# The recurrence's fp32 state written to SBUF instead of a PSUM bank

## What was changed

The first of the two tanh of a step writes its four fp32 columns to an SBUF tile, `state`, and VectorE's difference reads them there. The bank HF stays, with its few uses ahead of the recurrence and behind it. Operations, their number and their order are the same.

```diff
@@ -102,6 +102,7 @@
         h_lo = [sb(f"h_lo{i}", [P, P], fp16) for i in range(2)]
         h_near = [sb(f"h_near{i}", [P, P], fp16) for i in range(2)]
         xi16 = sb("xi16", [P, P], fp16)
+        state = sb("state", [P, P])
 
 
         F = {}
@@ -443,7 +444,7 @@
                 cols = slice(BATCH * k, BATCH * k + BATCH)
                 if not (r == 0 and k == 0):
                     act.wait_ge(z_ready, r * STEPS + k)
-                nc.scalar.activation(HF[:, cols], Z[par][:, cols], ACT.Tanh).then_inc(h_ready, 1)
+                nc.scalar.activation(state[:, cols], Z[par][:, cols], ACT.Tanh).then_inc(h_ready, 1)
                 nc.scalar.activation(h_near[par][:, cols], Z[par][:, cols], ACT.Tanh).then_inc(near_ready, 1)
 
             def foresee(r, par, k):
@@ -557,7 +558,7 @@
 
                 cols = slice(BATCH * k, BATCH * k + BATCH)
                 dve.wait_ge(h_ready, r * STEPS + (k + 1))
-                nc.vector.tensor_tensor(h_lo[par][:, cols], HF[:, cols], guess[par][:, cols],
+                nc.vector.tensor_tensor(h_lo[par][:, cols], state[:, cols], guess[par][:, cols],
                                         ALU.subtract).then_inc(hlo_ready, 1)
 
             def stats(bn, src, made):
```

## What the kernel has to compute

```python
def _L0_attn_ref(x, Wi, bi, Wh, bh):
    xi = jnp.einsum('btd,hd->bth', x, Wi) + bi

    def step(h, xt):
        h_new = jnp.tanh(xt + h @ Wh.T + bh)
        return (h_new, h_new)
    h0 = jnp.zeros((x.shape[0], Wh.shape[0]), dtype=x.dtype)
    _, hs = jax.lax.scan(step, h0, jnp.swapaxes(xi, 0, 1))
    return jnp.swapaxes(hs, 0, 1)
...
x = x + 0.5 * _L0_ffn_ref(_layernorm(x, axis=-1), L0_ffn_w_up, L0_ffn_w_down)
x = x + _L0_attn_ref(_layernorm(x, axis=-1), L0_attn_Wi, L0_attn_bi, L0_attn_Wh, L0_attn_bh)
x = x + 0.5 * _L0_ffn_ref(_layernorm(x, axis=-1), L0_ffn_w_up, L0_ffn_w_down)
...
```

## The kernel as it stood

| what | before |
|---|---|
| median of 3 runs | 663.66 us (663.54 to 664.37) |
| the profiled execution | 663.45 us, span 661.7 us |
| PE busy | 526.2 us (80%) |
| DVE busy | 530.4 us (80%) |
| ACT busy | 485.2 us (73%) |
| POOL busy | 300.2 us (45%) |
| first and last start of the state's tanh (L446) | 16.2 and 637.5 us |
| mean granted TensorE clock | 0.598 |

### One profiled run, no edit

The page is one execution under the profiler, slowest core; times in us unless marked ns, Lnnn a source line. Parts: engine busy times, 40 slices in busy tenths (PEclk is TensorE's granted clock), DMA queues, the critical chain, the costliest instruction groups (busy, mean ns, idle before and its releaser), DMA issues.

```text
span 661.7 us, 21798 instructions
## 1 busy us (share of the span) xinstructions
PE 526.2 (80%) x7164; PEld 403.7 (61%) x7164; DVE 530.4 (80%) x3050; ACT 485.2 (73%) x3656; POOL 300.2 (45%) x535
## 2 busy tenths in 40 slices
PE   4677788888878888887888888888888888888673
PEld 3565666666666666665666666666666666666552
DVE  5556888888888888888888888888888888877877
ACT  3677777777777777777777777777777777777651
POOL 3433444544444455444444544445444444544333
PEclk9999999855555555555555655555555555555555
DMA  7000000000000000000000000000000000000000
GB/s 191 17 2 6 11 2 11 9 11 10 10 7 5 10 11 9 10 10 5 7 10 11 10 11 9 6 7 10 9 11 9 11 1 11 10 10 9 10 2 12
DMA packets 15174, 8.87 MB, mean 13 GB/s; under 512 B 1298, under 2 KB 14932, under 8 KB 15060
## 3 DMA queue, kind: packets, MB, share of 16 engines
q1 hardware_dynamic: 15060, 7.48, 4.0%
HBM read 3.41 MB, written 2.10 MB: 8 GB/s over the span
## 4 chain that ended last, share of the span: by engine, by line
PE 59%; ACT 33%; issue 4%; DVE 2%; POOL 1%; DMA 1%; SPq 0%; DVEq 0%; ACTq 0%
PE U L1066 15%; PE ZP L1070 13%; ACT guess L457 10%; PE DN L1066 8%; PE Z L1066 8%; ACT HF L446 7%; ACT h_near L447 6%; PE TA L1066 5%; PE TA L1176 5%; PE Z L1070 3%; PE DN L1176 2%; PE ZP L1066 1%; ACT xn_hi L462 1%; ACT pre_g L474 1%; ACT post_a_hi L462 1%
## 5 line engine op out<-in xcount | busy, mean ns | idle before, releaser
L1066 PEld LDWEIGHTS Z<-guess,wh_parts 128*128 128x128 bf16 x3069 | 162.7, 106 | 216.0 <-issue 178.9
L457 ACT ACTIVATE guess<-ZP 128x4 f16<-128x4 f32 x1023 | 176.9, 173 | 134.2 <-PE ZP L1070 132.3
L1070 PE MATMUL ZP<-h_near,wh_low 128*128 128x4 f16 x1023 | 168.1, 164 | 109.7 <-ACT h_near L447 104.3
L560 DVE TENSOR_TENSOR h_lo<-HF,guess 128x4 f16<-128x4 f32 x1024 | 164.9, 161 | 112.6 <-ACT HF L446 95.8
L1066 PE MATMUL Z<-guess,wh_parts 128*128 128x4 f16 x3069 | 227.4, 167 | 0.0
L447 ACT ACTIVATE h_near<-Z 128x4 f16<-128x4 f32 x1024 | 173.4, 169 | 0.0
L1070 PE MATMUL Z<-h_lo,wh_low 128*128 128x4 f16 x1023 | 167.8, 164 | 0.0
L446 ACT ACTIVATE HF<-Z 128x4 f32<-128x4 f32 x1024 | 161.8, 158 | 0.0
L1093 PEld LDWEIGHTS <-wh_low 128*128 128x128 f16 x1023 | 140.8, 138 | 7.8
L1105 PEld LDWEIGHTS <-wh_low 128*128 128x128 f16 x1023 | 106.6, 104 | 0.0
L356 POOL TENSOR_TENSOR pre_g_parts<-pre_g,pre_g_parts 128x256 f16<-128x256 f32 x62 | 43.6, 703 | 43.6 <-ACT pre_g L474 43.6
(11 more groups left out here) (277 smaller groups left out, 1278.3 us busy)
## 6 DMA issues: line engine op xcount, KB each, us to landing
result<-X SPq DMA_DIRECT2D x32, 64.0 KB, 1.5
emb_before<-emb SPq DMA_DIRECT2D x30, 62.0 KB
X<-x SPq DMA_DIRECT2D x3, 512.0 KB, 7.5
emb_before<-emb SPq DMA_DIRECT2D x30, 2.0 KB
X<-x SPq DMA_DIRECT2D x1, 448.0 KB, 4.9
w<-w_up_t SPq DMA_DIRECT2D x1, 256.0 KB, 2.7
w<-w_down_t SPq DMA_DIRECT2D x1, 256.0 KB, 3.4
wmats<-window_mats SPq DMA_DIRECT2D x1, 192.0 KB, 5.1
```

Of the source, the lines that this page charges most:

```text
L457: nc.scalar.activation(guess[par][:, cols], (Z[par] if first else ZP)[:, cols], ACT.Tanh).then_inc(guess_ready, 1)
L560: nc.vector.tensor_tensor(h_lo[par][:, cols], HF[:, cols], guess[par][:, cols], ALU.subtract).then_inc(hlo_ready, 1)
L1066: return nc.tensor.matmul(dst, stationary, moving, start=start, stop=stop, skip_group_check=True)
L1070: return nc.tensor.add_instruction(mybir.InstMatmult(name=nc.get_next_instruction_name(), start_tensor_calc=start, stop_tensor_calc=stop, ...
```

## A guess before measuring

Two nearly tied paths were taken to close each recurrence step; 11 ns more tanh less about 5 ns slack left 6 ns on 1,023 steps, about 6 us, giving 669 us, range 662.5 to 675.5.

## Timing with the edit

Slower: a run takes 9.8% more time than it did.

The kernel with the state in SBUF takes 728.62 us (median; 728.42 to 728.8) against 663.71 us before (663.66 and a fourth run), a ratio of 1.098 with a 95% interval of 1.0967 to 1.0993. That is 65 us, or 63 ns in each of 1,024 steps.

A forecast was written before the change was run, and what follows sets the result against it.

The forecast's parts named there:

- a second path: In each recurrence step: state's tanh into HF, difference h_lo, then the Z product with h_lo; nearly ties with the other path.
- the first: In each recurrence step: the state's near copy h_near, the ZP product, then the Z product in TensorE's order; expected to stay.
- slack: On the path through h_lo, ahead of the Z product: estimated at 0 to 10 ns, not clearly negative.
- the sum: Per recurrence step: 11 ns less a slack of about 5 leaves 6 ns, on 1,023 steps about 6 us.
- The tanh that writes SBUF: State's tanh, ahead of the difference: 169 ns expected against 158 into PSUM, from two sisters at 169 and 173 ns.
- the place of its operand: VectorE's difference h_lo: fp32 operand in SBUF or PSUM makes no difference, so h_lo stays near 161 ns.
- a larger subtraction: On VectorE, used as evidence for h_lo: 280 ns with its fp32 operand in PSUM, 281 with it in SBUF.
- The way to a faster kernel: VectorE reads four SBUF columns over 11 ns faster and h_lo's path bound: some 4 ns back per step, about 660 us; faster 0.12.

## Looking back

### Why the prediction was wrong

The main cause of the 65 us: VectorE's small subtraction h_lo (the fp32 state less its fp16 guess), which closes every step of the recurrence, had one operand in PSUM and one in SBUF. Now both are in SBUF, and it waits, wherever it starts inside one of GpSimd's long SBUF subtractions or sums, until that instruction has ended. It takes up to 547 ns and not 161, in the mean 211, five long ones in each tile of 32 steps. With the read of SBUF alone, the tanh still writing PSUM, the kernel took 717.1 us, 53.5 above the 663.6 of before. With the state still read from SBUF, but the second operand taken from PSUM, no subtraction was over 160 ns and the kernel took 675.3 us. With the full change and GpSimd's instructions cut to a few columns it took 681.6; the same cut left the kernel before at 664.3.

Point by point:

- That a second path (tanh, subtraction and the product with it) nearly ties with the first and has 0 to 10 ns of slack was right. With the SBUF write alone that path grew by 16 ns in the tanh and 1 in the subtraction (161 to 162), and the step by 15.6 (16.0 us over 1,023 steps). That leaves about 1.5 ns of slack where the sum took 5. That the path binds also shows where the subtraction took its second operand from PSUM and was 4 ns shorter: that kernel was 4.2 us faster.
- The tanh that writes SBUF was to take 169 ns, 11 more. The mechanism was right and the size was off: it takes 174, 16 more. The 169 and 173 ns came from sister instructions that write fp16; the fp32 write had no row of this shape before. The Trainium skill, in "ScalarE: Activation LUTs", section "Step-by-step: what each stage is for", says that ScalarE's output into PSUM is faster than into SBUF; this case's rows agree, 158 ns against 174. The tanh was taken 5 ns too short and the slack, at 5 ns, some 3.5 ns too long; together they make 16 us where 6 were forecast (663.7 and 6 make 669.7, where the forecast said 669).
- That the place of its operand changes nothing for VectorE's subtraction, and h_lo stays near 161 ns, is the step that failed, for 49 of the 65 us. It was argued from a larger subtraction that takes 280 ns with its operand in PSUM and 281 in SBUF. That comparison prices the read when VectorE is undisturbed, and there it holds within 3 ns: the median is 164 ns. It says nothing on what both operands in SBUF do while GpSimd works, as the larger subtraction with both operands in SBUF never started inside one of GpSimd's long ones (292 ns at most). The small one starts inside GpSimd's long ones five times in each tile.
- The trace of before had signs of it, though not the price: no `tensor_tensor` of VectorE with both operands in SBUF starts inside one of GpSimd's long instructions there. In the trace of before, VectorE's `unit`, an fp32 `tensor_scalar` from SBUF to SBUF, took 0.45 us where it started inside GpSimd's subtraction, and its 30 instances ran from 447 to 451 ns; in the trace after, where they start 0.06 us ahead of its end, they take 275, and with GpSimd's instructions cut short in the kernel before, 286. It has one tensor operand and not two, so it shows that VectorE can wait for GpSimd, but not in which case this subtraction would. Started 0.09 us earlier, h_lo, with its PSUM operand, went through the same GpSimd instruction in 0.16. The nearer sign is on GpSimd's side: its first lower part of a tile (`pre_g_parts`) has a median of 743 ns where it starts while VectorE updates X from two SBUF tensors, in 28 tiles, and 668 to 671 in the other three. The Trainium skill, in "SBUF — State Buffer", section "Who interferes with whom", states both sides: a VectorE instruction with two SBUF inputs contends with a GpSimd instruction that reads SBUF, and one with at most one SBUF input, outside the modes that use two ports, doesn't. The runs agree for the subtraction, with 559 ns at most for two operands in SBUF and 165 or less with either one of them in PSUM; `unit` was slowed with one tensor operand, and no run shows in which mode it ran.
- The way to a faster kernel was to be that VectorE reads SBUF faster than PSUM by more than 11 ns. No run shows that: with GpSimd out of the way h_lo was 164 ns in the median with both operands in SBUF, 163 with the fp16 guess in SBUF and 159 with the fp32 state in SBUF and the other in PSUM.

The terms add up: 16.0 us for the write by itself and 49.3 us for h_lo's longer busy time in the full change against that run (215.6 less 166.3), which makes 65.3, where 65 were measured.

### What to carry to other kernels

Before moving an operand of a VectorE instruction from PSUM to SBUF, count how many operands it has in SBUF then, and lay its starts beside GpSimd's long instructions: one that starts inside such an instruction and has both operands in SBUF waited here for its end, and the mean of an undisturbed instruction doesn't show that. Where the instruction closes a recurrence, each such meeting is paid in full: h_lo's busy time grew by 49.3 us and the kernel by 49.1. Here five meetings in 32 steps cost three times what the slower write cost. A temporary that one engine writes and VectorE reads at once was well placed in PSUM here, as its other operand lay in SBUF.

### What the runs showed of the hardware that was not expected

- The wait isn't tied to all of GpSimd's time. GpSimd's powers of one column take 0.55 us, and h_lo with both operands in SBUF goes through them; the timeline of after:

```profile
300.31 0.55 POOL L363 TENSOR_TENSOR n_r<-n_mv,p_mhalf 128x1 f32<-128x1 f32 x1 [1.05 <-DVE n_mv L569]
...
300.58 0.16 DVE L561 TENSOR_TENSOR h_lo<-state,guess 128x4 f16<-128x4 f32 x1 [0.34 <-ACT state L447]
```

  Only the start of a power counts. Those that started 17 ns behind the start of one of two columns took 0.19 us, and those that started 39 ns behind one of one column took 0.16; both ended 0.20 to 0.21 us behind its start, while the powers last 0.55 and 0.70 us. The Trainium skill, in "SBUF — State Buffer", section "Summary: rules for kernel authors", says that when VectorE has two SBUF inputs and the GpSimd instruction reads SBUF, the second to issue blocks until the first finishes. The long subtractions agree with that (h_lo ends within 0.02 us of their end); the powers don't, if their span in the trace is what they take.
- TensorE's granted clock didn't matter. Before, it was at the 2.4 GHz level (1.00) until 120 us and at or near the 1.2 GHz level (0.50 to 0.52) from 150 us on, and TensorE got through 575 matmuls in the 50 us from 60 us and 1,151 in the 100 us from 200 us, 11.5 a microsecond at both levels. The changed kernel kept 1.00 throughout and got 10.4 a microsecond. The same kernel took the same time at either level: the kernel before 663.45 us at 1.00 and 663.29 at 0.57, the one with the write alone 679.46 us at 0.99 and 679.47 at 0.51.
- Moving both ends of the transfer costs 4.4 us less than the sum of the two alone. 3.7 of them show in h_lo's busy time: the slower write makes it start later inside GpSimd's instruction, and the wait is shorter.
